# Second layer's input product: whole-number bf16 weights against x in two bf16 planes, scales moved into the Gelu

## The diff under test

The fourth step of the rounding, the multiplication by the scale, is left out for the input weights, so `win` holds whole numbers, and is stored as bf16 (every whole number from -128 to 127 is exact in bf16). The rounded x stays a whole number too, and is split into two bf16 arrays: `xhigh` is x/256 rounded to a whole number, `xlow` the remainder of x/256. The product of each group is the sum of four bf16 matmuls, two feature chunks by two planes, in the same PSUM bank. The scale of x, the scale of the weight column and the factor 256 are multiplied into `step1`, one number for each hidden feature, and the Gelu reads it as a per-partition scale operand. `xhigh` lies where the float32 input weights were, `xlow` and the intermediate `xpart` in regions that are free in this stage. `step1` adds 8 columns to the region `small`, so every region behind it starts 32 bytes later.

```diff
-                   ("tgate", 8), ("small", 926),
+                   ("tgate", 8), ("small", 934),
...
-        win = region("Pr", 0, 2 * FF)
+        win = region("Pr", 0, FF).bitcast(BF16)
...
+        step1 = scratch(8)
...
+        xhigh = w1f["winT"].bitcast(BF16).rearrange("p (k n) -> p k n", k=KC)
+        xlow = region("qT", 0, KC * B * T // 2).bitcast(BF16).rearrange("p (k n) -> p k n", k=KC)
+        xpart = region("kT", 0, KC * T).rearrange("p (k n) -> p k n", k=KC)
...
                     for k in range(KC):
-                        ins = nc.tensor.matmul(PS[:, f % 4, :], win[:, k * FF + f * P:k * FF + (f + 1) * P],
-                                               XNT[:, k, rows_of(b)], start=k == 0, stop=k == KC - 1)
+                        for plane in (xhigh, xlow):
+                            ins = nc.tensor.matmul(PS[:, f % 4, :], win[:, k * FF + f * P:k * FF + (f + 1) * P],
+                                                   plane[:, k, rows_of(b)], start=k == 0 and plane is xhigh,
+                                                   stop=k == KC - 1 and plane is xlow)
                     ins.then_inc(s["h_psum"], 1)
...
-                    nc.scalar.activation(Hall[:, f, rows_of(b)], PS[:, f % 4, :], ACT.Gelu, bias=w1f["bin"][:, f:f + 1]
+                    nc.scalar.activation(Hall[:, f, rows_of(b)], PS[:, f % 4, :], ACT.Gelu, bias=w1f["bin"][:, f:f + 1],
+                                         scale=step1[:, f:f + 1]
                                          ).then_inc(s["h"], 1)
...
             dve_scale(v, 0, ch)
+            nc.vector.tensor_scalar(step1, aw[:, 16:24], ax[:, 10:11], 256.0, ALU.mult, ALU.mult)
             base = ch.after()
             with v.Fori(0, B) as b:
-                ch = Chain(v, dve_step, base, b, 1)
+                ch = Chain(v, dve_step, base, b, 3)
                 v.wait_ge(s["xq_act"], b + 1)
                 x = XNT[:, :, rows_of(b)]
-                ch.link(nc.vector.tensor_scalar(x, x, ROUND, 32767.0, ALU.subtract, ALU.min))
-                nc.vector.tensor_scalar(x, x, -32768.0, ax[:, 10:11], ALU.max, ALU.mult).then_inc(s["xq"], 1)
+                ch.link(nc.vector.tensor_scalar(x, x, ROUND - 32768.0, ROUND + 32767.0, ALU.max, ALU.min))
+                ch.link(nc.vector.tensor_scalar(xpart, x, ROUND, 1.0 / 256, ALU.subtract, ALU.mult))
+                ch.link(nc.vector.tensor_scalar(xhigh[:, :, rows_of(b)], xpart, ROUND, ROUND, ALU.add, ALU.subtract))
+                nc.vector.tensor_tensor(xlow[:, :, rows_of(b)], xpart, xhigh[:, :, rows_of(b)], ALU.subtract
+                                        ).then_inc(s["xq"], 1)
                 ch.close()
...
-                        link(g.tensor_scalar(wf, wf, 127.0, -128.0, ALU.min, ALU.max))
-                        ins = g.tensor_tensor(wf, wf, inv, ALU.mult)
+                        ins = g.tensor_scalar(wf, wf, 127.0, -128.0, ALU.min, ALU.max)
+                        if i:
+                            link(ins)
+                            ins = g.tensor_tensor(wf, wf, inv, ALU.mult)
                     ins.then_inc(sq["w1"], 1)
```

## The computation

```python
def quantize_w8_per(w, axis):                       # one scale for each column of w
    amax = max(abs(w), axis);  scale = 127.0 / amax
    return clip(round(w * scale), -128, 127) / scale

def quantize_a16(x):                                # one scale for all of x
    scale = 32767.0 / max(abs(x))
    return clip(round(x * scale), -32768, 32767) / scale

xn = layernorm(x)
h  = gelu(quantize_a16(xn) @ quantize_w8_per(W_in) + b_in)      # 2048 x 256 by 256 x 1024
y  = quantize_a16(h) @ quantize_w8_per(W_out) + b_out           # 2048 x 1024 by 1024 x 256
x  = x + tanh(g_ffn[1]) * y
```

## Baseline

| what | value |
|---|---|
| three runs | 2677.98, 2678.07, 2680.01 us; median 2678.07 us |
| profiled execution, its own time | 2680.02 us |
| its span, first to last instruction | 2678.2 us |
| time outside the span | 1.8 us |
| mean granted TensorE clock | 0.942 of full speed |
| stage `l1ffn`, first transpose to last matmul of L1188 | about 751 to 898 us |
| input product, TensorE busy | 57.5 us |

### Its profile

The page is one execution under the profiler, slowest core; times in us unless marked ns, Lnnn a source line. Parts: engine busy times, 40 slices in busy tenths (PEclk is TensorE's granted clock), DMA queues, the critical chain, the costliest instruction groups (busy, mean ns, idle before and its releaser), DMA issues.

```text
span 2678.2 us, 31639 instructions
## 1 busy us (share of the span) xinstructions
PE 2368.1 (88%) x11514; PEld 1582.4 (59%) x11514; DVE 1294.4 (48%) x2748; ACT 909.0 (34%) x2037; POOL 657.0 (25%) x643
## 2 busy tenths in 40 slices
PE   5898979888869959999689897999998888999998
PEld 3454655545535647777344465644455665888885
DVE  5766266563465551111385826365744448333335
ACT  3444236353335212222254623245632211111113
POOL 4034241113301322222110013210012104444434
PEclk9989989999879969999799998999999979999999
DMA  6000000000000232221100000000000000676754
GB/s 223 1 1 1 0 1 1 1 1 1 0 8 1 123 120 67 100 98 61 57 17 1 1 1 1 0 1 1 1 1 17 0 32 37 218 231 221 231 170 159
DMA packets 46986, 147.68 MB, mean 55 GB/s; under 512 B 5824, under 2 KB 30528, under 8 KB 38784
## 3 DMA queue, kind: packets, MB, share of 16 engines
q1 hardware_dynamic: 35440, 114.87, 12.3%
q0 software_dynamic: 11424, 31.21, 3.9%
HBM read 119.84 MB, written 26.21 MB: 55 GB/s over the span
## 4 chain that ended last, share of the span: by engine, by line
PE 75%; DVE 14%; ACT 4%; issue 3%; POOL 1%; DMA 1%; ACTq 0%; POOLq 0%; DVEq 0%; SPq 0%
PE PS L2432 8%; PE PS L993 6%; PE PS L984 6%; PE PS L587 6%; PE PS L2121 5%; PE PS L2135 5%; PE PS L617 4%; PE PS L2446 4%; PE PS L528 3%; PE PS L943 3%; PE PS L2263 3%; DVE arena L691 3%; PE PS L567 3%; PE PS L774 2%; PE PS L1188 2%
## 5 line engine op out<-in xcount | busy, mean ns | idle before, releaser
L648 ACT ACTIVATE arena<-PS,arena 128x512 f32<-128x512 f32 (+3 forms) x512 | 305.7, 605 | 206.2 <-DVE arena L691 173.2
L691 DVE TENSOR_REDUCE arena<-PS 128x1 f32<-128x512 f32 (+3 forms) x512 | 273.4, 584 | 137.7 <-PE PS L593 84.7
L587 PE MATMUL PS<-arena 64*128 64x512 f32 (+3 forms) x1024 | 294.0, 568 | 30.8 <-ACT arena L648 20.2
L299 POOL TENSOR_TENSOR arena<-arena 128x4 f32<-128x4 f32 x41 | 46.9, 1145 | 756.9 <-DVE arena L310 443.1
L2432 PE MATMUL PS<-arena 128*128 128x256 f32 (+2 forms) x1128 | 215.1, 347 | 0.9 <-DVE arena L2477 0.9
L2432 PEld LDWEIGHTS PS<-arena 128*128 128x128 f32 (+1 forms) x1128 | 181.8, 182 | 28.7 <-issue 1.3
L587 PEld LDWEIGHTS PS<-arena 64*128 64x128 f32 x1024 | 104.2, 187 | 142.5 <-ACT arena L648 93.8
L617 PE MATMUL PS<-arena 128*128 128x128 f32 x1280 | 172.8, 280 | 16.4 <-ACT arena L648 12.8
L872 POOL TENSOR_TENSOR arena<-arena 128x512 f32<-128x512 f32 (+2 forms) x108 | 88.8, 825 | 381.5 <-ACT arena L843 375.9
L617 PEld LDWEIGHTS PS<-arena 128*128 128x128 f32 x1280 | 139.4, 143 | 71.4 <-ACT arena L648 48.0
L984 PE MATMUL PS<-arena 128*128 128x512 f32 x384 | 168.0, 594 | 3.1 <-ACT arena L1001 3.1
(11 more groups left out here) (398 smaller groups left out, 3945.7 us busy)
## 6 DMA issues: line engine op xcount, KB each, us to landing
arena<-e SPq DMA_DIRECT2D x49, 1088.0 KB, 5.4
arena<-e SPq DMA_DIRECT2D x8, 2048.0 KB, 9.2
arena<-yslots SPq DMA_DIRECT2D x22, 512.0 KB, 7.4
arena<-w3a SPq DMA_DIRECT2D x1, 4106.0 KB, 14.0
yslots<-zeros SPq DMA_DIRECT2D x1, 4096.0 KB, 32.2
arena<-w3b SPq DMA_DIRECT2D x1, 3593.0 KB, 20.2
arena<-w0a SPq DMA_DIRECT2D x1, 2054.0 KB, 13.1
arena<-w0f SPq DMA_DIRECT2D x1, 2052.0 KB, 21.0
```

The lines of the kernel that those rows point to most:

```text
L587: ins = nc.tensor.matmul(PS[:, hh, 0:w], q[:, t * P:(t + 1) * P], k[:, 0:w], start=True, stop=not cfg["causal"])
L648: nc.scalar.activation(PRB[m % 6][:, 0:w], PS[:, hh, 0:w], ACT.Exp, bias=nmax[:, m:m + 1], accum_out=rsum[:, col:col + 1]).then_inc(s["pro ...
L691: nc.vector.tensor_reduce(nmax[:, m:m + 1], PS[:, hh, 0:w], AX, ALU.max, negate=True).then_inc(s["nmax"], 1)
```

## On the chip

Faster: a run takes 0.86% less time than it did.

The changed kernel takes **2654.85 us** (median; 2653.5 to 2661.18), beside 2679.04 us for the kernel before on the same chip: a ratio of 0.9914, 95% interval 0.9898 to 0.9930, or 18.7 to 27.3 us less. The forecast was 2654.8 in a range of 2651.5 to 2662.0.

A forecast was written before the change was run, and what follows sets the result against it. TensorE was taken as the bound, 75% of the chain's span. A 23.6 us gain up to the last maximum, less 0.25 at the output product, took 2680.0 to 2656.6 profiled; less 1.95 to the median, 2654.8 us, range 2651.5 to 2662.

The forecast's parts named there:

- The row: Input product on TensorE: a bf16 row of 512 columns takes 0.216 us at full clock, against 0.427 in float32.
- Rival 4: Input product: the bf16 row keeps its 0.427 us whatever the type, 2.1 us slower, 2680.2 us; chance 0.03.
- The start: Four VectorE instructions precede the input product, which starts 3.79 us after the first rounding, 2.05 us later than before.
- rival 3: VectorE becomes the bound, rounding to bf16 taking 2.80 us; maxima end 7.0 us later, 2661.8 us; chance 0.06.
- The Gelu: ScalarE's Gelu with a second per-partition operand: 0.770 us, pitch about 0.68, 6.8 us a batch against TensorE's 6.9.
- Rival 1: Table load stops ScalarE: 1.38 us idle at each of four loads, maxima 4.0 us later, 2658.8 us; chance 0.09.
- VectorE: Behind the input product VectorE is free 0.9 us ahead of the last batch's sixth Gelu; its maxima end at 813.6.
- 1.7 us in view: Last maxima on VectorE: two Gelu groups now take 1.7 us, not 3.4, so 1.7 us of maximum is no longer hidden.
- the last 4.6 us of the chain: Sign of the forecast: VectorE, no longer TensorE, stands in the chain's last 4.6 us ahead of the scale.
- The rest: GpSimd's four lost multiplications, copies into `win` as bf16 and the 32 bytes of shift: nothing, 1 us either side.
- Rival 2: Clock swings in the input product: half the rows at half clock, 0.32 us on average, 2667 us; chance 0.07.
- The half clock at the two starts: Starts of input and output products: 3.5 us at half clock each, bounds 3.0 and 6.0; output product loses 0.25 us.

The follow-up runs named there:

- e4: Changed kernel with the input product back in float32 without the two bf16 planes, the rest of the change kept: 2681.48 us, ratio 1.0012 to the kernel before.
- e9: The changed kernel run again without an edit: 2656.92 us, ratio 0.9923 to the kernel before.
- e7: Changed kernel with ScalarE's Gelu loop written out, so the table loads once: 2658.98 us (one run), first rounding to last maximum 38.38 us.
- e5: Changed kernel with VectorE's maxima cut into eight pieces: 2651.39 us, ratio 0.9896 to the kernel before; first rounding to last maximum 37.24 us.
- e10: Changed kernel with GpSimd's four multiplications put back, by ones, a second run: 2655.38 us, ratio 0.9918 to the kernel before.
- e11: Changed kernel with 24 idle bf16 matmuls ahead of the input product: 2653.47 us, ratio 0.9907 to the kernel before.
- e12: Changed kernel with 24 idle matmuls ahead of each of the two products and the maxima in eight pieces: 2656.09 us, ratio 0.9916 to the kernel before.
- e6: Changed kernel with 32 idle bf16 matmuls between the input and output products: 2652.51 us, ratio 0.9893 to the kernel before.
- e8: Changed kernel with maxima in pieces, Gelu loop written out and 24 idle matmuls ahead of the output product: 2649.52 us, ratio 0.9884 to the kernel before.
- after: The changed kernel itself, in its first run: 2654.85 us, ratio 0.9914 to the kernel before.
- e1: Changed kernel with GpSimd's four multiplications put back, by ones, first run: 2658.99 us, ratio 0.9928 to the kernel before.

## Looking back

### Why the prediction was right, and where it was not

**Right in mechanism.**

- *The row.* 0.216 us, as forecast; bf16 weight loads of 0.103 us are hidden. Rival 4 (row not cheaper) is refuted by the pitch, and e4 shows that the row is the whole gain.
- *The start.* The four instructions took 0.69, 0.69, 0.69 and 1.23 us; rival 3 (slow rounding to bf16) is refuted by L1294's 694 ns. In e9, which has all 128 rows, TensorE starts 0.25 us behind the fourth, 3.90 us after the first rounding; 3.79 was predicted. The two fetched addresses cost 0.12 us a step, not 0.07 (770.65 to 771.50 is 0.85).
- *The Gelu.* 0.781 us, pitch 0.68, ScalarE level with TensorE. (The prediction's rows give a pitch of 0.66, which is 0.770 less the overlap of 0.11; the 0.68 that it used, and that was measured, does not follow from them.) The sixth Gelu came 0.4 us late, which e7 gave back as 0.40. Rival 1 (a drain at the table load) is refuted: 0.01 us from load to Gelu, 0.08 from Gelu to load. The Trainium skill, "ScalarE: Activation LUTs", section "What ACT_TABLE_LOAD costs", gives about 1283 ns for the load, which is the mean here too, and about 1380 ns of drain at a switch to a different set. Three of the loop's four loads repeat the Gelu's own table: no drain appears at them, and they do not test the switch.
- *VectorE.* It waited 1.08 us for the sixth Gelu (0.9 predicted), and the last maximum ends 3.28 us after the last Gelu's 805.42 (3.4 predicted; before 1.3, where the prediction has 1.2). Of "1.7 us in view", e5 recovered 1.5. That VectorE stands in the last 4.6 us of the chain shows nothing, though the prediction lists it as a sign: it stands there before as well.
- *The rest.* GpSimd's multiplications: nothing, by e9 and e10. The copy of the weights into `win`, for which the prediction had no row, costs the same in either type: on VectorE 1.22 us as bf16 (L1282), 1.23 as float32 (L1275).
- *Rival 2, the swinging clock.* From 779.6 to 804.5 it stood at 1.00. The Trainium skill, "TensorE: Matmul & The Clock Gate", section "A second HAM failure mode: psum-queue depth-cycling", describes a swing for rows of this type and width, where TensorE idles briefly between groups; here, with four banks and 0.5 us of waits for ScalarE, there was none.

**Wrong in one size.** The half clock at the two starts was taken as the mean of three stretches of before, 3.5 us. It was 5.8 us at the input product (in e9 from 775.41 to about 781.2) and 5.0 at the output product, still inside the bound of 6.0. That costs (5.8 - 3.5) / 2 = 1.15 us in the first, which with 0.11 at the start makes up the 1.05 us by which the gain of 22.55 fell short of 23.6, within 0.2; and 1.03 in place of 0.25 in the second. The place's own 4.45 us of before lay nearer than the mean. TensorE waited there longer than before (8.5 us in e9, 6.3 before), but that the longer wait made the half clock longer is not shown.

So the stage gave 21.5 us, not 23.4. That the median fell on the forecast to 0.05 us is luck: the comparison's own interval is 18.7 to 27.3 us, and holds both, and the last step of the sum, 2656.6 less 1.95, gives 2654.7 and not 2654.8.

### What to carry to other kernels

When a stage's bound is halved, list the other engines' own time in it first: here TensorE's 13.7 us a batch became 6.9, and ScalarE with 6.9 us a batch and VectorE with 36.7 for the whole stretch came next, so that halving the rows once more was worth 2.1 us of 13.8. What ends last behind the loop (the maxima here) was sized for the slow loop and comes into view; cutting it gave 1.5 us. And where single executions differ by more than an edit is worth, compare landmarks inside the stage, not spans.

### What the runs showed of the hardware that was not expected

- The half clock behind an idle stretch does not follow from the length of that stretch alone. Ahead of the output product TensorE was idle 7.7 us in the changed kernel and in e11; the product then ran 5.0 us at 0.50 in the one and 3.1 in the other, and 3.1 in e12 after only 2.56 us. With 0.80 and 0.98 us (e6, e8) it held 1.00. Nor is it chance of an execution: in the four with the same stage (after, e9, e1, e10) the output product took 57.99 to 58.00 us. What sets the length stays open.
- The first layer takes a different time in each execution: the stage's start lies between 767.9 and 778.7 us over the fourteen profiled executions of the table, with a granted clock of 0.91 to 0.97 from 100 to 300 us.
